# The first expert tile's up layer goes into the last attention turn, its down layer and top-8 ahead of the last output projection

## The edit

`layer_up(0)` writes banks 1 and 3 and stands after the query and key step in turn B-1; ScalarE applies its SiLU between `exps(t, 1)` and `take_prob(t, 1)` of that turn, and takes the transposed tile B-3 after it. `layer_down(0)` opens turn B, `similarities(0)` (banks 7 and 1) follows `turn_prob` there, and VectorE runs `top_keys(0)` before the last `take_context`. The last projection moves into expert turn -1, behind `layer_up(1)` and two inner products; the last residual and its statistics run inside `top_experts(0)`, after `bshift`.

```diff
-        up_bank = lambda t: (5, 6) if at(t, 0) else (3, 4)
+        up_bank = lambda t: (1, 3) if at(t, 0) else (3, 4)
-        sim_bank = lambda t: (7, 0) if at(t, 0) else (0, 1)
-        xn1_bank = lambda t: 1 if at(t, B - 1) else 3
+        sim_bank = lambda t: (7, 1) if at(t, 0) else (0, 1)
+        xn1_bank = lambda t: 0 if at(t, B - 1) else 3
...
 ScalarE, attention(t)
+                if at(t, B):
+                    take_hp(0)
                 if there(t - 1):
                     take_sums(t - 1)
                 if there(t):
                     take_prob(t, 0)
                     exps(t, 1)
+                if at(t, B - 1):
+                    silu_up(0, 0)
+                    silu_up(0, 1)
                 if there(t + 2):
                     squares(t + 2)
-                if there(t - 2):
+                if there(t - 2) and not at(t, B - 1):
                     take_xn1(t - 2)
                 if there(t):
                     take_prob(t, 1)
+                if at(t, B - 1):
+                    take_xn1(t - 2)
                 if there(t + 2):
                     take_v(t + 2)
-                if at(t, B - 1):
-                    silu_up(0, 0)
-                    silu_up(0, 1)
-                if at(t, B):
-                    take_hp(0)
...
 VectorE, attention(t)
+                if at(t, B):
+                    top_keys(0)
                 if there(t - 1):
                     take_context(t - 1)
...
-                if there(t - 1):
+                if there(t - 1) and not at(t, B):
                     residual(t - 1)
...
+                if at(t, B):
+                    dve.wait_ge(s("iota_ready"), 1)
+                    top_experts(0, last_residual)
+
+            def last_residual():
+                residual(B - 1)
+                all_stats(B - 1)
...
             steps(dve, attention, 2, chain, behind=1)
-            top_keys(0)
-            dve.wait_ge(s("iota_ready"), 1)
-            top_experts(0)
...
 TensorE, turn_xn1(t)
                 if at(t, B - 1):
-                    pe.wait_ge(s("hp_ready"), 2)
+                    pe.wait_ge(s("x1_done"), B)
+                if at(t, B - 3):
+                    pe.wait_ge(s("h_t_ready"), 2)
...
 TensorE, attention(t)
                 if there(t + 2):
                     queries_keys(t + 2)
+                if at(t, B - 1):
+                    layer_up(0)
+                if at(t, B):
+                    layer_down(0)
                 if there(t - 1):
                     spread_sums(t - 1)
                 if there(t):
                     turn_prob(t, 0)
-                if there(t - 1):
+                if there(t - 1) and not at(t, B):
                     project(t - 1)
-                if there(t - 2):
+                if there(t - 2) and not at(t, B - 1, B):
                     turn_xn1(t - 2)
                 if there(t + 2):
                     values(t + 2)
                 if there(t):
                     turn_prob(t, 1)
+                if at(t, B - 1):
+                    turn_xn1(t - 2)
+                if at(t, B):
+                    similarities(0)
+                    turn_xn1(t - 2)
                 if there(t + 1):
                     scores(t + 1)
                 if there(t):
                     context(t)
...
-                if at(t, B - 1):
-                    layer_up(0)
-                if at(t, B):
-                    layer_down(0)
-                    similarities(0)
...
 TensorE, layer_up(t)
                 if at(t, 0):
                     pe.wait_ge(s("ffn_in"), 64)
-                    pe.wait_ge(s("xn1_t_ready"), 1)
-                    pe.wait_ge(s("prob_t_ready"), G * B)
+                    pe.wait_ge(s("qk_ready"), B)
+                    pe.wait_ge(s("q_t_ready"), B)
+                    pe.wait_ge(s("xn1_t_ready"), B - 3)
...
 TensorE, experts(t)
                     inner(t + 1, 0)
                     inner(t + 1, 1)
                 if at(t, -1):
+                    project(B - 1)
                     turn_xn1(B - 1)
```

More of the change, by code:

```diff
@@ L775, in attention, with all_stats @@
                     norm_qk(t + 2)
[L776 to L780, removed]
+                elif there(t - 1) and not at(t, B):
+                    all_stats(t - 1)
+                if at(t, B):
[4 more added lines that the diff above has]
+                all_stats(B - 1)
+            def all_stats(t):
+                for part in range(3):
+                    if part:
+                        link(last_stats)
+                    last_stats = stats_x1(t, part)
             def top_keys(t):
@@ L1099, in layer_down @@
                 pe.wait_ge(s("h_t_ready"), 2 * (t + 1))
-                if at(t, 0):
-                    pe.wait_ge(s("qk_ready"), B)
                 reuse(pe, "by_k_ready", 4 * (t - 1))
@@ L1109, in similarities @@
                 pe.wait_ge(s("hp_ready"), 2 * (t + 1))
-                if at(t, 0):
-                    pe.wait_ge(s("x1_done"), B)
                 if at(t, 1):
```

## The computation

```python
x = x + tanh(g_xattn) * xattn(layernorm(x), ctx)        # 16 heads, 112 + 16 keys
hs = layernorm(x)
h = silu(hs @ W_up.T + b_up) @ W_down.T + b_down        # "up layer" 256 -> 1024, "down layer" -> 128
q = h @ W_q.T                                           # two halves, 8 heads
sim = einsum(q, keys)                                   # 16 rows of 45 similarities for each token
scores, idx = top_k(sim, 8)                             # for each half and head
sc, pk = top_k(scores_x[:, None] + scores_y[None], 8)   # "top_experts"
z = silu(einsum(h, down_embed[indices]) * softmax(sc))
x = x + tanh(g_ffn) * einsum(z, up_embed[indices])
```

## The kernel as it stood

| | |
|---|---|
| time, median of 3 runs | 424.6 us (422.77 to 425.93) |
| the profiled execution | 423.27 us, span 421.6 us |
| mean granted TensorE clock | 0.960 |
| PE (TensorE) busy | 347.2 us, 82% of the span |
| DVE (VectorE) busy | 333.3 us, 79% |
| ACT (ScalarE) busy | 219.2 us, 52% |
| chain that ended last | DVE 41%, PE 35%, "issue" 13%, ACT 8% |
| last tile: context times inverse sums, L738 | DVE, 150.54 us, takes 0.69 |
| last tile: output projection, L1024 | PE, 151.28 us, takes 2.70 |
| last tile: residual, L744, and variance, L751 to L758 | DVE, 154.09 to 155.80 us |
| first expert tile: `bshift`, L805 | DVE, 166.57 us |
| second expert tile: down layer, L1105 | PE, 168.88 us, takes 3.06 |
| lo_scratch broadcast, L330 | issued 175.28 us, lands after 7.0 |
| granted clock, 151 to 159 us and 166 to 175 us | 0.79 and 0.81 |

### One profiled run, no edit

One profiled execution on the slowest core, in us unless ns is written; L12 is line 12 of the kernel. 1 busy time (PEld: TensorE's weight loads), 2 busy tenths in 40 slices (PEclk: granted clock), 3 DMA queues, 4 the chain that ended last, 5 costly groups with the idle time before them and its releaser, 6 DMA issues.

```text
span 421.6 us, 13163 instructions
## 1 busy us (share of the span) xinstructions
PE 347.2 (82%) x5180; PEld 301.6 (72%) x5180; DVE 333.3 (79%) x1160; ACT 219.2 (52%) x468; POOL 29.2 (7%) x62
## 2 busy tenths in 40 slices
PE   0874887987866866847999999999998998993996
PEld 0663666775755755647898898898997997983985
DVE  3748877887786218799979899989989899899570
ACT  1144547646563435635855755746746647643510
POOL 4110111120122013000000000000000000000000
PEclk9969999899999989859999999999999999997999
DMA  7125343000000000225004104105005005005000
GB/s 240 59 68 172 116 131 110 1 19 19 0 2 0 3 0 1 109 96 203 2 3 148 70 2 166 48 0 206 7 0 213 0 0 213 0 2 214 5 14 14
DMA packets 15029, 28.18 MB, mean 67 GB/s; under 512 B 4882, under 2 KB 13332, under 8 KB 13844
## 3 DMA queue, kind: packets, MB, share of 16 engines
q1 hardware_dynamic: 14996, 27.73, 18.9%
HBM read 26.54 MB, written 1.18 MB: 66 GB/s over the span
## 4 chain that ended last, share of the span: by engine, by line
DVE 41%; PE 35%; issue 13%; ACT 8%; DMA 1%; DVEq 1%; SPq 0%; ACTq 0%
PE wide L1181 9%; PE wide L1162 6%; DVE wt_hi L899 6%; PE bank L1024 4%; DVE pick L808 3%; DVE area L864 2%; DVE z_k L875 2%; DVE area L874 2%; PE bank L1162 2%; DVE side_i L834 2%; DVE smax L720 2%; PE bank L1105 2%; PE bank L1190 2%; DVE top_i L792 1%; DVE area L738 1%
## 5 line engine op out<-in xcount | busy, mean ns | idle before, releaser
L1190 PE MATMUL bank<-up_sb,area 128*128 128x256 f32 x256 | 57.2, 382 | 0.7 <-ACT area L581 0.7
L1190 PEld LDWEIGHTS bank<-up_sb,area 128*128 128x128 f32 x256 | 48.0, 190 | 7.0 <-ACT area L581 0.8
L1181 PEld LDWEIGHTS wide<-wt_hi,area 128*128 128x128 bf16 x1536 | 40.4, 96 | 13.0 <-DVE wt_hi L899 8.2
L1181 PE MATMUL wide<-wt_hi,area 128*128 128x32 bf16 x1536 | 41.2, 177 | 8.4 <-DVE wt_hi L899 8.4
L542 ACT ACTIVATE area<-wide 128x512 bf16<-128x512 f32 x72 | 41.0, 599 | 7.7 <-PE wide L1128 5.1
L864 DVE TENSOR_TENSOR area<-lo_hi_k,iota_row 128x2048 bf16<-128x2048 bf16 x32 | 38.8, 1220 | 1.3 <-issue 1.3
L1162 PE MATMUL wide<-area 128*128 128x32 bf16 x1152 | 31.7, 178 | 5.3 <-DVE area L849 5.3
L1162 PEld LDWEIGHTS wide<-area 128*128 128x128 bf16 x1152 | 30.4, 97 | 5.7 <-DVE area L849 5.6
L899 DVE TENSOR_TENSOR wt_hi<-pick_hi,wt_part 64x1024 bf16<-64x1024 bf16 (+1 forms) x54 | 33.8, 626 | 0.7
L460 ACT ACTIVATE area<-area 128x1024 f32<-128x1024 f32 x16 | 17.0, 1065 | 28.0 <-DVE area L724 28.0
L581 ACT ACTIVATE area<-wide 128x512 f32<-128x512 f32 x32 | 19.1, 598 | 20.6 <-PE wide L1181 19.8
(11 more groups left out here) (167 smaller groups left out, 717.2 us busy)
## 6 DMA issues: line engine op xcount, KB each, us to landing
area<-lo_scratch SPq DMA_DIRECT2D x8, 2048.0 KB, 7.3
up_sb<-up SPq DMA_DIRECT2D x1, 2048.0 KB, 9.3
x<-x SPq DMA_DIRECT2D x1, 1024.0 KB, 5.7
area<-x_t SPq DMA_DIRECT2D x8, 128.0 KB, 2.0
wup_sb<-w_up_t SPq DMA_DIRECT2D x1, 1024.0 KB, 5.0
down_sb<-down_t SPq DMA_DIRECT2D x1, 1024.0 KB, 4.9
out<-y_out SPq DMA_DIRECT2D x8, 128.0 KB, 7.1
area<-w_kv SPq DMA_DIRECT2D x1, 512.0 KB, 4.0
```

Of the source, the lines that this page charges most:

```text
L1181: last = mm(bank[scatter_bank[q]][:, j * 2 * EC:(j + 1) * 2 * EC], pick_k[:, pair, :], wt_hi[:, part, pair, :], start=part == 0, stop=part ...
L1190: last = mm(bank[2][:, 0:D], wt_e[:, c, :], up_sb[:, c, :], start=c == 0, stop=c == EC - 1)
```

## Expected

Between the loops a chain of single steps, not a busy engine, was taken to bound: first top-8 5.8 us earlier, about 3.1 given back, so 424.6 - 2.7 = 421.9 us, range 418.8 to 424.8.

## Timing with the edit

Run time stayed within half a per cent, up by 0.38%.

The changed kernel takes 425.69 us (median of 19 runs, 423.91 to 427.10) against 423.56 us for the kernel before in the same rounds (19 runs, 422.22 to 426.08). The ratio is 1.0038 with a 95% interval of 1.0020 to 1.0056: slower by 0.4% (0.5% between the medians), where 421.9 us had been forecast.

The account below looks back on a forecast made before the run.

Parts of the forecast that it names:

- goes back: Inside the first tile's top-8 work: VectorE's product (0.69), residual and variance (1.7), perhaps 0.7 projection wait; about 3.1 us lost.
- the expert numbers: End of the first tile's expert choice, before at 172.62 us: to come 2.7 us earlier.
- A first top-8 earlier by 5.8 us: Between attention and expert loop: the first top-8 starts near 153.5 us instead of 159.28.
- The last context was to end 3.9 us later: Last full attention turn: table load and SiLU (3.46 us) plus some 0.4 from the up layer; context ends at 147.8.
- the sum allowed 5.7 us: From the last context's end to the first top-8: down layer 2.73 us, then 2.34, and a little for sums between.
- 179.6 had been forecast: Start of the gather before the expert loop: near 179.6 us, a gain the expert loop carries to its end.
- the other path: From the last residual over the second down layer to the second top-8: moves by about 2.9 us.
- second wall: Before the row masks: the broadcast landed at 182.3 us in the kernel before, just as VectorE reached them at 182.34.
- one way to a loss: Waits for moved SiLU and projection lower TensorE's clock throughout; down, similarity, second up and inner steps grow 3.5 us: about 425.5.

Follow-up runs that it names:

- the early fill: Changed kernel with only GpSimd's zero fill of `wt_hi` put ahead of the last variance's power, to run beside the first top-8: 419.9 us, ratio 0.9929.
- its three other places: Fill ahead of the last variance (419.9 us) or behind the first tile's numbers (420.25), both changed kernel; or waiting for `bshift` in the kernel before (427.5).

## Afterwards

### Why the prediction was wrong

**The cause of the measured outcome.** The kernel became 0.4% slower because GpSimd's 5.22 us zero fill of `wt_hi` fell on a VectorE bit shift in `top_experts(0)` (the choice of the first tile's experts) and held it: 4.71 us instead of 0.20. With nothing but the fill moved to another place, the changed kernel took 419.9 us, 0.7% less than the kernel before (ratio 0.9929, interval 0.9903 to 0.9954) instead of 0.4% more. With the fill put beside the same shift in the kernel before, that one lost 0.9% (427.5 us). Between the changed kernel and the one with the early fill lie 1.0038 / 0.9929 = 1.1% of the time, 4.6 us, known to about 1.3 us by the two intervals. The shift itself is 4.5 us longer. Between the two profiled executions lie 5.7 us: the row masks start 4.25 us later (182.68 for 178.43), and another 1.4 us comes behind them, where TensorE's clock was low (below).

**How an untouched instruction came into the way.** The diff doesn't name the fill. It is the last entry of GpSimd's list, behind the power and shift of the last tile's variance. The change takes that variance out of a stretch where VectorE waited and puts it in the middle of `top_experts(0)`. GpSimd then does that power and shift, and 0.2 us after the start of the latter the fill begins, at 163.76; VectorE reaches its bit shift at 164.31 and gets through at 169.02. Before, the fill ran from 156.84 to 162.06, beside VectorE's MAX8 and FIND_INDEX8 of the first top-8, which took their usual 0.99 us for eight and 0.20 us.

**The step that failed.** The prediction said that about 3.1 us "goes back", for VectorE's product, residual and variance within the top-8 work, and that the expert numbers come 2.7 us earlier. That sum held VectorE's own instructions and its wait for the projection, and put at nothing what the moved variance releases on another engine. In the changed kernel that unseen term measured 4.5 us. With the fill ahead of the variance the forecast 3.1 was right: from the first top-8 to the numbers it took 168.76 - 152.42 = 16.34 us, for 172.62 - 159.28 = 13.34 before, so 3.0 us went back. In the changed kernel it was 172.99 - 152.20 = 20.79 us, 7.45 more, of which 4.5 is the held shift.

**The gain itself was there, in part by luck.** A first top-8 earlier by 5.8 us was forecast; it came at 152.20 instead of 159.28, 7.1 earlier, of which 0.7 is an attention loop that happened to reach its last scores sooner (130.49 for 131.17 us). Two errors of the sum partly cancel. The last context was to end 3.9 us later than before; counted from the last scores, the step behind it began 4.55 later (147.80 for 143.93 us). From there to the top-8 the sum allowed 5.7 us, and it took 4.40: the down layer ran in 2.05 us instead of 2.73, and no sums stood between. With the early fill the row masks started at 178.43 us, where 179.6 had been forecast, and the time fell by 0.7% of 423.09 = 3.0 us, where 2.7 had been forecast. There the other path that the prediction named, from the residual over the second tile's down layer to its top-8, ended last: that top-8 started at 171.27 instead of 175.16 us, 3.9 earlier, where about 2.9 had been forecast.

**The broadcast as second wall.** The prediction had the transfer landing just as VectorE comes to the row masks. With the shift held, VectorE was through with the second tile's `bshift` at 180.34 and then idled 2.35 us for the transfer, since the numbers that it spreads had been late; the two transfers, 1.81 and 7.01 us, stood on the chain that ended last.

**TensorE's clock.** The prediction named one way to a loss: waits for the moved SiLU and projection drop TensorE to the lower clock throughout, its steps grow by 3.5 us, and the time is about 425.5 us. That 425.69 us was measured is no sign of it: from 140 to 190 us the mean granted clock was 0.83 before and after, and with the early fill the gain came with both waits in place. But the low stretches moved, and one did come behind the wait for the SiLU. Behind 2.23 us of idle time TensorE ran for most of 144 to 148 us at the lower of its two levels (1.2 of 2.4 GHz), and the last context and its sums ran there, together 1.5 us longer. First after, then before, each with the clock of its stretch (stretch, us, busy time of PE, PEld, DVE, ACT and POOL, granted clock, DMA share, GB/s):

```profile
143.49 0.41 PE L956 MATMUL bank<-ident,xn 128*128 128x128 f32 x2 [2.23 <-ACT h_t L528]
...
144.40 1.93 PE L1013 MATMUL bank<-area 128*32 128x128 f32 x32 [0.51 <-ACT area L466]
...
146.08 1.79 PE L1016 MATMUL bank<-area,sum_ones 128*32 128x128 f32 x32
```

```profile
144.00:148.00 4.00, 3.60 (x65) 3.42 (x66) 0.07 (x1) 1.02 (x3) 0.00 (x0) 0.57 0.01 4
```

```profile
142.05 1.08 PE L1002 MATMUL bank<-area 128*32 128x128 f32 x32 [1.21 <-ACT area L466]
...
142.92 1.08 PE L1005 MATMUL bank<-area,sum_ones 128*32 128x128 f32 x32
```

```profile
142.00:144.00 2.00, 1.95 (x65) 1.79 (x65) 0.00 (x0) 0.00 (x0) 0.47 (x2) 1.00 0.03 8
```

The early fill has this stretch too (the context took 1.93 us there), so it is no part of the difference between the two. Another low stretch is. In the changed kernel's execution TensorE was at the lower level for most of 199 to 202 us, after an idle time of 2.40 us, and the third tile's down layer ran there. First its row after, then the one before:

```profile
198.13 3.24 PE L1121 MATMUL bank<-h_t,wdown_sb 128*128 128x128 f32 x16 [2.40 <-ACT h_t L528]
```

```profile
197.80 2.05 PE L1105 MATMUL bank<-h_t,wdown_sb 128*128 128x128 f32 x16 [2.27 <-ACT h_t L526]
```

The mean granted clock of four microseconds around each was 0.59 and 1.00:

```profile
198.00:202.00 4.00, 3.65 (x17) 3.46 (x19) 3.92 (x8) 1.65 (x6) 0.00 (x0) 0.59 0.57 236
```

```profile
197.00:201.00 4.00, 3.20 (x26) 3.05 (x27) 3.94 (x7) 2.83 (x9) 0.00 (x0) 1.00 0.70 285
```

That explains why this execution's span grew by 1.9 us although the row masks came only 0.34 later: from the masks to the end it took 240.8 us, for 239.3 before, and 239.4, 239.6 and 239.1 with the fill in its three other places, where that down layer took 2.05. Whether most executions of the changed kernel have this low stretch, and whether the held shift brings it about, was not tried.

### What to carry to other kernels

Moving a step moves all that it releases on other engines: before a reordering, follow each moved result to its consumers and read what stands behind them in their lists, down to a fill that nobody waits for soon. A VectorE instruction of few elements that takes many times its usual time is to be compared with what GpSimd does in the same moment, since no row names GpSimd as the releaser. Work without a deadline near, such as a zero fill, goes beside instructions that were measured not to mind it.

### What the runs showed of the hardware

A GpSimd fill of 128x6144 bf16 holds a VectorE shift with one source (128x64 uint32, SBUF to SBUF) completely: the shift ended 0.04 and 0.05 us after the fill, in two kernels, and 0.19 to 0.20 us is its time alone. MAX8 (1.88 us for 16) and FIND_INDEX8 (0.20 us from PSUM, 0.22 from SBUF) beside the same fill took what they take without it.

The Trainium skill, page "SBUF — State Buffer", section "SBUF: two separate sides", says that VectorE in a two-port mode and GpSimd take a shared pair of ports by turns, each for a whole instruction, so that "the other fully blocks". By that rule a VectorE instruction in such a mode that comes after the start of the fill waits for its end; the trace agrees, with 4.71 and 3.73 us for shifts that end with it, though no row shows in which mode the shift runs.
